# A four-stage transformer kernel on one core: the last addition's loads move into the stage before it, the shared expert's blocks change places, and the attention values get a semaphore of their own

## The chip, the cores and the metric

The kernel runs on one core of one Trainium2 chip. The metric is the device time of one execution in microseconds (us). Before the change it is 1948.74 us, the median of three runs (1946.56 to 1949.37).

## What is computed

The input `x` is 4 batches of 1024 tokens with 128 features. Two layers follow each other; each is attention and then a mixture of experts, both on the layer norm of `x`, and both added to `x`:

```
x = x + L0_attn(layernorm(x))   # 16 heads of 64, softclamp, causal
x = x + L0_ffn(layernorm(x))    # 8 experts, the best one of each token, relu, 512 wide
x = x + L1_attn(layernorm(x))   # 16 heads of 8, rotary, keys and values through a latent of 64;
                                # query page >= key page, pages of 32 tokens
x = x + L1_ffn(layernorm(x))    # 8 experts, 2 per token, swiglu, 352 wide, plus a shared swiglu expert
```

The change touches the last two. `L1_ffn` is

```
scores = softmax(xt @ gate_w.T);  topk_w, topk_i = top_k(scores, 2)
y = sum over the two chosen e of  topk_w * ((silu(xt @ w1[e]) * (xt @ w3[e])) @ w2[e])
y = y + (silu(x @ sw1) * (x @ sw3)) @ sw2          # the shared expert, 192 wide
```

## The kernel before

Everything is written out by hand: each engine has its own list of steps, and semaphores tie the lists together. `x` stays in SBUF for the whole run as 128 partitions by 32 tiles of 128 features; batch b owns tiles 8b to 8b+7. Stages follow one another. A stage is one or more blocks; at the end of a block each engine drains (a DRAIN instruction in its queue) and then all engines meet at a barrier.

**attention1** (line 1566) is the second layer's attention. It runs 16 units, one for each batch and group of four heads. A unit has 24 slots; in each of them TensorE (PE) computes scores of this unit, the product with the values for a chunk two slots behind, and the maxima of the scores of the units ahead (L1773). SP loads the queries, keys and values of unit u+2 at the start of unit u with `load_rows` (line 1058): nine DMAs for the queries and nine for the keys (L1068), each of 8 rows in SBUF, and last one DMA for the values (L1070) of 128 rows. There are three buffers. All 19 count on one semaphore of the buffer, `st_loaded`. In `pe_step`, at slot 15 of unit u, PE waits until `st_loaded` says that all 19 for unit u+2 have landed, since from there on it computes maxima of unit u+2. These maxima read the queries and keys; the values are first read in `pe_pv` (L1759) two units later.

**dispatch_last2** (line 2037) is the first block of the last stage, ffn1. It does two things side by side. One is the routing of the last batch: the heads are projected and added to `x`, the layer norm is taken (`dve_statistics` to `dve_normed`), the normed rows are transposed (`pe_turn`, L1431), copied to `xt_all` by ScalarE (L2136), multiplied with the gate (`pe_gating`, L1439), VectorE (DVE) chooses two experts per token (`dve_choose`, 11 steps), PE counts ranks (`pe_rank`, L1447 and L1449), DVE turns them to rows (`dve_ranks`, `dve_place`), and GpSimd (POOL) scatters 16 tiles of rows to `x_rows` (L1562). DVE then computes which expert each tile of rows belongs to (`tile_table`). The other is the shared expert of all 4096 tokens, in 8 blocks of 512 tokens. A block n is: `pe_up` (L2003, L2004: 4 products, each two matmul instructions), Silu on ScalarE (`act_up`, L2021), the product of the two halves on DVE (`dve_up`, L2028), `pe_down` (L2013) and the addition to `x` on DVE (`dve_down`, L2034). `h_ps` and `g_ps` are single buffers, and PE runs `pe_up` and `pe_down` of a block directly behind each other, so within a block PE waits for ScalarE and DVE. Blocks 6 and 7 need the last batch's `xt_all`. The order is written out: on PE block 0 stands ahead of the transposes, block 1 between the gate and the ranks, and blocks 2 to 7 after the ranks; on DVE block 0 stands ahead of the logits, block 1 ahead of the ranks, block 2 ahead of `tile_table`, and 3 to 7 behind it.

**expert_tiles** (line 2230) is the second block of ffn1: 71 tiles of 128 rows, each with its expert's weights. POOL writes each result to `y_entries` in DRAM with an indirect DMA (L2283). At its end POOL waits until all of these have landed, drains, and the barrier (L2391) follows.

**add_entries** (line 2418) is the third block. SP loads the two entries of each token back from `y_entries`, in 8 DMAs of 512 KB (4 batches, 2 choices, L2436), through a ring of four buffers. DVE multiplies each part with its weights (L2456, one instruction over 128x1024) and adds it to `x` (L2460, another one). ScalarE's queue stores each finished batch to the output (L2445), and waits for the four stores.

Of the kernel before, what the change touches and what calls it, by code (L numbers as in the profile page):

```python
# [7 lines left out]
ACT = mybir.ActivationFunctionType  # L8
# [8 lines left out]
P = 128  # L17
# [1012 lines left out]
class Projected:  # L1030
# [6 lines left out]
    def __init__(self, nc, kit, xt_all):  # L1037
# [12 lines left out]
        self.st_loaded = [nc.alloc_semaphore(name=f"a1_st_loaded{i}") for i in range(self.BUFS)]  # L1050

    STORES = 2 * PARTS + 1
    ST_DMAS = 2 * PARTS * PARTS + 1

    def all_semaphores(self):
        return self.stored + self.st_loaded

    def load_rows(self, sp, parts_dram, v_dram, n, b3):
# [11 lines left out]
        sp.dma_start(self.v_st[b3][:], of(of(v_dram, batch), quad)).then_inc(self.st_loaded[b3], 16)  # L1070
# [496 lines left out]
def attention1(nc, kit, sem, ident, parts_dram, v_dram, kept, out, scale, routes, routes_from):  # L1567
# [23 lines left out]
    with ExitStack() as ctx:  # L1591
# [158 lines left out]
        def pe_pv(pe, m, b3, i):  # L1750
# [286 lines left out]
def dispatch_last2(nc, kit, sem, tag, routes, starts_dram, x_rows, w_loads, weights, tile_expert, tile_source, shared):  # L2037
# [9 lines left out]
    with ExitStack() as ctx:  # L2047
# [20 lines left out]
        with nc.Block() as block:  # L2068
# [26 lines left out]
            def _(pe):  # L2095
# [11 lines left out]
                blocks(0, 1)  # L2107
                for half in range(2):
                    pe.wait_ge(attended, half + 1)
                    routes.pe_turn(pe, last, half, bank[half][:]).then_inc(turned, 1)  # L2110
                pe.wait_ge(xt_out, 2)
                routes.pe_gating(pe, last, bank[0][:]).then_inc(gated, 1)
                blocks(1, 2)
                routes.pe_rank(pe, last, bank[1][:]).then_inc(ranked, 1)
                blocks(2, BLOCKS)

            @block.scalar
            def _(act):
# [11 lines left out]
                blocks(0, 1)  # L2130
# [7 lines left out]
                blocks(1, BLOCKS)  # L2138
# [5 lines left out]
            def _(dve):  # L2144
# [62 lines left out]
                blocks(0, 1)  # L2207
# [5 lines left out]
                blocks(1, 2)  # L2213
# [5 lines left out]
                blocks(2, 3)  # L2219
# [3 lines left out]
                blocks(3, BLOCKS)  # L2223
# [6 lines left out]
def expert_tiles(nc, kit, sem, tag, ident, N, tile_expert, tile_source, wa_all, wb_all, NC, gated, biased, x_rows, y_entries):  # L2230
# [11 lines left out]
    with ExitStack() as ctx:  # L2242
# [175 lines left out]
def add_entries(nc, kit, sem, tag, x, weights, entries_dram, choices, out):  # L2418

    RING = 4  # L2420
    with ExitStack() as ctx:
        k = kit.scope(ctx)
        got = k.sb(f"{tag}_got", [P, RING, TILES, D])
        arrived = [sem(f"{tag}_arrived{i}") for i in range(RING)]
        added, stored = sem(f"{tag}_added"), sem(f"{tag}_stored")
        per_part = 1 if weights is None else 2
        parts = [(b, c) for b in range(BATCH) for c in range(choices)]

        with nc.Block() as block:

            @block.sync
            def _(sp):
                for n, (b, c) in enumerate(parts):
                    ge(sp, added, (n - RING + 1) * per_part)
                    first = (c * ALL_TILES + b * TILES) * P
# [212 lines left out]
```

## Time and profile before

| | us |
|---|---|
| median of three runs | 1948.74 |
| the profiled execution, as timed | 1950.35 |
| its span, from the first to the last instruction | 1948.6 |
| attention1 | about 1105 to 1669 |
| dispatch_last2 | 1669.9 to 1750.2 |
| expert_tiles of the last stage | 1750.9 to 1920.8 |
| add_entries, with the last store | 1920.9 to 1948.6 |

The profile is one execution. Times are microseconds from the start of the span. PE is TensorE's matmuls, PEld its weight loads, DVE VectorE, ACT ScalarE, POOL GpSimd, SP SyncE; a "q" behind a name (SPq, POOLq) is that engine's instruction queue. TensorE's granted clock is given as a share of 2.4 GHz: 1.00 is 2.4 GHz, 0.50 is 1.2 GHz. A row of the timeline merges like instructions that follow each other: its second number is their busy time together. What is in brackets is the idle time before it on that engine and who ended it.

### The profile page before, as it was taken

What the parts mean: (1) busy time and instruction counts of PE and PEld (TensorE: products, weight loads), DVE (VectorE), ACT (ScalarE), POOL (GpSimd) and SP (SyncE); (2) the same over time, 40 slices, a digit from 0 to 9 for tenths busy, and PEclk for the clock granted to TensorE, in tenths of its full rate; (3) what the DMA queues carried; (4) which work ended last, traced back from release to release, by engine and by line L of the source; (5) the groups of instructions that cost most, each with busy time, mean ns of one, the idle gap of its engine ahead of it and who ended that gap; (6) DMA issues with size and microseconds to landing.
All of it is one profiled execution on the core that took longest, in us unless ns stands there. A gap on an engine that the chain in (4) does not pass through costs nothing. (4 is left out here: it accounts for less than half of the span.)

```text
span 1948.6 us, 35568 instructions
## 1 busy us (share of the span) xinstructions
PE 1722.2 (88%) x12164; PEld 1027.3 (53%) x12164; DVE 1370.3 (70%) x2912; ACT 1221.0 (63%) x1720; POOL 508.2 (26%) x813
## 2 busy tenths in 40 slices
PE   5999999999999999993957499999999999669992
PEld 3556665665566555653953233344334333439992
DVE  6667777776877777774548688888888884346665
ACT  5888888878888887861654246656665667214441
POOL 1221121123122312121441112212512524223441
PEclk9999999999999999995988679999999999799996
DMA  5111111101111111103233513231311310312225
GB/s 179 53 36 39 39 38 37 38 25 48 39 39 36 50 29 33 36 24 137 62 87 119 182 32 61 37 57 32 78 37 43 71 32 15 126 32 57 60 60 142
DMA packets 101189, 115.66 MB, mean 59 GB/s; under 512 B 15467, under 2 KB 75212, under 8 KB 100397
## 3 DMA queue, kind: packets, MB, share of 16 engines
q1 hardware_dynamic: 90294, 98.12, 18.5%
q0 software_dynamic: 6592, 13.56, 2.1%
q10 hardware_dynamic: 4160, 2.10, 0.4%
q8 instruction: 86, 1.41, 0.3%
q14 instruction: 57, 0.47, 0.1%
HBM read 78.86 MB, written 34.41 MB: 58 GB/s over the span
## 5 line engine op out<-in xcount | busy, mean ns | idle before, releaser
L1723 ACT ACTIVATE a_p<-a_score 128x1024 f32<-128x1024 f32 (+3 forms) x384 | 302.8, 810 | 223.6 <-PE a_score L1745 217.1
L1849 DVE TENSOR_REDUCE a_mx<-a_misc 128x1 f32<-128x512 f32 (+3 forms) x768 | 380.0, 548 | 52.2 <-PE a_misc L1776 39.5
L306 ACT ACTIVATE a_p<-a_score 128x1024 f32<-128x1024 f32 (+3 forms) x384 | 292.7, 816 | 36.2 <-PE a_score L343 35.1
L248 POOL TENSOR_SCALAR_AFFINE_SELECT a_p<-a_p 128x256 f32<-128x256 f32 x256 | 126.0, 523 | 639.1 <-ACT a_p L324 639.1
L1773 PE MATMUL a_misc<-a_k,a_q 72*128 72x512 bf16 (+3 forms) x768 | 252.1, 349 | 33.6 <-DVE a_out L1967 20.7
L324 ACT ACTIVATE a_p<-a_p 128x2560 f32<-128x2560 f32 (+1 forms) x128 | 274.0, 2140 | 1.1
L362 PE MATMUL a_out<-a_p,a_v 128*64 128x512 f32 (+3 forms) x1536 | 268.9, 492 | 0.0
L343 PE MATMUL a_score<-a_q,a_k 64*128 64x512 f32 (+3 forms) x2304 | 266.4, 361 | 2.8 <-ACT a_p L306 1.5
L1745 PE MATMUL a_score<-a_q,a_k 128*128 128x512 bf16 (+3 forms) x768 | 234.5, 330 | 6.8 <-ACT a_p L1723 6.6
L343 PEld LDWEIGHTS a_score<-a_q,a_k 64*128 64x128 f32 x2304 | 185.0, 186 | 85.1 <-issue 40.8
L522 DVE TENSOR_TENSOR a_part<-a_part,a_p 128x1024 f32<-128x1024 f32 (+3 forms) x256 | 223.7, 874 | 7.5 <-ACT a_p L324 0.7
L1696 POOL TENSOR_SCALAR_AFFINE_SELECT a_p<-a_p 128x256 f32<-128x256 f32 x256 | 114.7, 451 | 385.8 <-ACT a_p L1723 384.9
L1773 PEld LDWEIGHTS a_misc<-a_k,a_q 72*128 72x128 bf16 x768 | 76.1, 99 | 212.1 <-DVE a_mx L1849 141.9
L362 PEld LDWEIGHTS a_out<-a_p,a_v 128*64 128x64 f32 x1536 | 101.7, 136 | 151.4 <-issue 140.7
L1759 PE MATMUL a_out<-a_p,a_v 128*16 128x512 f32 (+3 forms) x1536 | 163.4, 497 | 10.5 <-POOL a_p L1696 10.5
L2283 POOL DMA_INDIRECT f_y_entries<-e_ys,e_entry x110 | 110.3, 1003 | 173.3 <-ACT e_ys L2325 119.9
L494 DVE TENSOR_TENSOR a_q<-a_misc,a_q 128x512 fp32r<-128x512 f32 x64 | 44.2, 691 | 129.3 <-ACT a_q L267 129.3
L1776 PE MATMUL a_misc<-a_page_mask,a_identb 128*128 128x128 bf16 x512 | 117.2, 230 | 0.0
L528 DVE RECIPROCAL a_rsum<-a_misc 128x512 f32<-128x512 f32 x32 | 107.2, 3349 | 6.7 <-PE a_misc L415 6.7
L2299 PE MATMUL e_h<-e_xst,e_wa 128*128 128x128 f32 x738 | 105.2, 283 | 4.2 <-ACT e_xst L2333 3.0
L2312 PE MATMUL e_y<-e_wb,e_ht 128*128 128x128 f32 x738 | 101.2, 276 | 0.8 <-DVE e_ht L2371 0.5
L1745 PEld LDWEIGHTS a_score<-a_q,a_k 128*128 128x128 bf16 x768 | 72.7, 99 | 51.4 <-ACT a_p L1723 18.8
(300 smaller groups left out, 2607.9 us busy)
## 6 DMA issues: line engine op xcount, KB each, us to landing
a_xt<-xt SPq DMA_DIRECT2D x31, 512.0 KB
a_q<-qk_parts SPq DMA_DIRECT2D x144, 64.0 KB
a_k<-qk_parts SPq DMA_DIRECT2D x144, 64.0 KB
e_xs<-f_x_rows SPq DMA_DIRECT2D x110, 64.5 KB, 1.8
qk_parts<-p_part SPq DMA_DIRECT2D x24, 256.0 KB, 4.5
xt<-a_p SPq DMA_DIRECT2D x9, 512.0 KB, 3.6
a_w<-in_l_attn_w SPq DMA_DIRECT2D x32, 128.0 KB, 2.9
values<-xt_all SPq DMA_DIRECT2D x4, 1024.0 KB, 5.3
```

Source lines behind the costliest of these rows:

```text
L248: last = nc.gpsimd.affine_select(out=blk, in_=blk, compare_op=ALU.is_ge, fill=0.0, base=0, pattern=[[0, 2], [1, P]], channel_multiplier=-1)
L306: nc.scalar.activation(chunk_of(prob[p], c), score_ps[:, c % 2, :, 0:width], ACT.Tanh, scale=scale / clamp).then_inc(tanh_done, 1)
L324: nc.scalar.activation(prob[p][:, a:at + 2 * width], prob[p][:, a:at + 2 * width], ACT.Exp, scale=clamp).then_inc(exp_done, 1)
L343: last = nc.tensor.matmul(score_ps[:, i % 2, h, 0:width], k_hl[p][rows, of_k, j * P:(j + 1) * P], q_hl[p][rows, of_q, q0:q0 + width], star ...
L362: mm = nc.tensor.matmul(out_ps[h * DH:(h + 1) * DH, half, HALF - width:HALF], v[p][:, j, h * DH:(h + 1) * DH], chunk_of(prob[p], i)[:, h, ...
L522: ins = nc.vector.tensor_tensor(part[:, :, cols], a, b, ALU.add)
L1723: nc.scalar.activation(prob[s % RING][:, :, 0:width], score_ps[:, s % 2, :, 0:width], ACT.Exp, scale=scale).then_inc(exp_done, 1)
L1745: mm = nc.tensor.matmul(score_ps[:, s % 2, h2, 0:width], k_st[b3][:, h, j * P:(j + 1) * P], q_st[b3][:, h, q0:q0 + width], start=True, sto ...
L1759: mm = nc.tensor.matmul(out_ps[h * OUT_ROWS:h * OUT_ROWS + V_COLS, HALF - width:HALF], v_st[b3][:, j, h, :], prob[slot][:, h % 2, 0:width] ...
L1773: mm = nc.tensor.matmul(misc[:, bank, 0:keys], q_st[bn][0:ROWS, h, t * P:(t + 1) * P], k_st[bn][0:ROWS, h, key0:key0 + keys], start=True, ...
L1776: mm = nc.tensor.matmul(misc[:, bank, keys - P:keys], identb[:], page_mask[:], start=False, stop=True)
L1849: nc.vector.tensor_reduce(m[c][:, h, t:t + 1], misc[:, bank, 0:keys], AX_X, ALU.max).then_inc(free, 1)
```

## The change

Three things. In attention1 the values' DMA counts on a semaphore of its own, `v_loaded`; PE waits for it at the first chunk of a unit's product with the values, and the wait at slot 15 counts the 18 other DMAs.

In dispatch_last2 block 1 moves ahead of the transposes, block 2 between transposes and gate, block 3 between gate and ranks, and blocks 4 to 7 stand behind the ranks; on DVE blocks 0 to 2 stand ahead of the logits, 3 ahead of the ranks, 4 ahead of `tile_table`, 5 to 7 behind it.

The last addition becomes a class `Entries`. Its eight buffers (4 KB per partition each) are allocated ahead of expert_tiles. SP issues the eight loads at the end of its list in expert_tiles, after it has itself waited for the last scatters. In the last block DVE weighs and adds the first choice in one instruction per tile (128x128, 8 per batch), ScalarE weighs the second choice in place, one instruction per tile, and DVE adds it with one instruction over 128x1024. The stores are issued by SP.

```diff
-    ST_DMAS = 2 * PARTS * PARTS + 1
+    ST_DMAS = 2 * PARTS * PARTS
...
-        sp.dma_start(self.v_st[b3][:], of(of(v_dram, batch), quad)).then_inc(self.st_loaded[b3], 16)
+        sp.dma_start(self.v_st[b3][:], of(of(v_dram, batch), quad)).then_inc(self.v_loaded[b3], 16)
...
             if j == 0:
                 ge(pe, out_evac[1 - half], m + half)
+                if half == 0:
+                    pe.wait_ge(kept.v_loaded[b3], 16 * (m // BUFS + 1))
...
@@ dispatch_last2, PE
-                blocks(0, 1)
+                blocks(0, 2)
                 for half in range(2):
                     pe.wait_ge(attended, half + 1)
                     routes.pe_turn(pe, last, half, bank[half][:]).then_inc(turned, 1)
+                blocks(2, 3)
                 pe.wait_ge(xt_out, 2)
                 routes.pe_gating(pe, last, bank[0][:]).then_inc(gated, 1)
-                blocks(1, 2)
+                blocks(3, 4)
                 routes.pe_rank(pe, last, bank[1][:]).then_inc(ranked, 1)
-                blocks(2, BLOCKS)
+                blocks(4, BLOCKS)
...
@@ dispatch_last2, ScalarE: blocks(0, 1) becomes (0, 2), blocks(1, BLOCKS) becomes (2, BLOCKS)
@@ dispatch_last2, DVE
-                blocks(0, 1)
+                blocks(0, 3)
                 dve.wait_ge(gated, 1)
...
-                blocks(1, 2)
+                blocks(3, 4)
                 dve.wait_ge(ranked, 1)
...
-                blocks(2, 3)
+                blocks(4, 5)
                 tile_table()
...
-                blocks(3, BLOCKS)
+                blocks(5, BLOCKS)
...
@@ expert_tiles
                 steps(sp, sp_step)
+                if load_entries is not None:
+                    for r in range(XS):
+                        sp.wait_ge(stored[r], 16 * ((N + XS - 1 - r) // XS))
+                    load_entries(sp)
...
@@ add_entries becomes class Entries
+    def load(self, sp):
+        for b, c in self.parts:
+            at = (c * ALL_TILES + b * TILES) * P
+            sp.dma_start(self.got[b][c][:], self.entries_dram[at:at + SEQ, :].rearrange("(t p) d -> p t d", p=P))\
+                .then_inc(self.arrived[b, c], 16)
...
             @block.sync
+                for b in range(BATCH):
+                    sp.wait_ge(self.added, b + 1)
+                    sp.dma_start(out[b].rearrange("(t p) d -> p t d", p=P), x[:, b * TILES:(b + 1) * TILES, :])\
+                        .then_inc(self.stored, 16)
+                sp.wait_ge(self.stored, 16 * BATCH)
...
             @block.scalar
+                for b in range(BATCH):
+                    act.wait_ge(self.arrived[b, 1], 16)
+                    for t in range(TILES):
+                        at = ALL_TILES + b * TILES + t
+                        nc.scalar.activation(got[b][1][:, t, :], got[b][1][:, t, :], ACT.Copy, scale=weights[:, at:at + 1])\
+                            .then_inc(self.weighed, 1)
...
             @block.vector
+                for b in range(BATCH):
+                    dve.wait_ge(self.arrived[b, 0], 16)
+                    for t in range(TILES):
+                        at = b * TILES + t
+                        nc.vector.scalar_tensor_tensor(x[:, at, :], got[b][0][:, t, :], weights[:, at:at + 1], x[:, at, :],
+                                                       ALU.mult, ALU.add).then_inc(self.first_added, 1)
+                    dve.wait_ge(self.first_added, (b + 1) * TILES)
+                    dve.wait_ge(self.weighed, (b + 1) * TILES)
                     to = x[:, b * TILES:(b + 1) * TILES, :]
-                    nc.vector.tensor_tensor(to, to, part, ALU.add).then_inc(added, 1)
+                    nc.vector.tensor_tensor(to, to, got[b][1][:], ALU.add).then_inc(self.added, 1)
```

## Rows read from the trace of the kernel before

**Rows 1.** The page: busy us of each engine, share of the span, instructions.
```profile
PE 1722.2 (88%) x12164; PEld 1027.3 (53%) x12164; DVE 1370.3 (70%) x2912; ACT 1221.0 (63%) x1720; POOL 508.2 (26%) x813
```
**Rows 2.** Waits, 1100 to 1670: who waited for whom: us in total, times, longest.
```profile
PE a_misc L1773 <- DMA a_v<-values: 5.1, 4, 2.1
```
**Rows 3.** Windows, attention1: us, busy (count) per engine, PEclk, DMA share, GB/s.
```profile
1187.00:1188.00 1.00, 0.21 (x4) 0.00 (x0) 0.32 (x2) 0.35 (x1) 0.00 (x0) 1.00 0.52 70
1188.00:1189.00 1.00, 0.00 (x0) 0.00 (x0) 0.00 (x0) 0.00 (x0) 0.00 (x0) 1.00 0.26 72
```
**Rows 4.** Timeline of dispatch_last2: start us, us, engine line op out<-in.
```profile
1681.76 3.78 PE L2013 MATMUL es_y<-es_w,es_ht 96*128 96x128 f32 x16 [3.76 <-DVE es_ht L2028]
1685.34 1.88 PE L1431 MATMUL d_bank<-ident,d_xn 128*128 128x128 f32 x8
1687.90 1.95 PE L1439 MATMUL d_bank<-r_gate,xt_all 128*128 128x8 f32 x16 [0.68 <-ACT xt_all L2136]
1692.71 0.23 DVE L1530 TENSOR_TENSOR r_one<-r_number,r_first 128x64 bf16<-128x64 f32 x1
1700.64 0.97 POOL L1562 DMA_INDIRECT f_x_rows<-d_xn,r_rows_of  x1 [35.90 <-DVE r_rows_of L1552]
1706.11 0.69 DVE L2034 TENSOR_TENSOR x<-x,es_y 128x512 f32<-128x512 f32 x1 [2.14 <-PE es_y L2013]
1708.02 8.36 SPq L2083 DMA_DIRECT2D f_x_rows<-d_blank  x8
1715.98 3.79 PE L2013 MATMUL es_y<-es_w,es_ht 96*128 96x128 f32 x16 [6.47 <-DVE es_ht L2028]
1720.29 0.97 POOL L1562 DMA_INDIRECT f_x_rows<-d_xn,r_rows_of  x1 [0.31 <-issue]
1732.26 2.05 PE L2013 MATMUL es_y<-es_w,es_ht 96*128 96x128 f32 x16 [1.40 <-DVE es_ht L2028]
1735.01 1.02 PE L2004 MATMUL es_g<-xt_all,es_w 128*96 128x512 f32 x2
1739.15 2.05 PE L2013 MATMUL es_y<-es_w,es_ht 96*128 96x128 f32 x16 [1.40 <-DVE es_ht L2028]
```
**Rows 5.** Windows of dispatch_last2, columns as in rows 3.
```profile
1686.00:1687.00 1.00, 1.00 (x6) 0.85 (x4) 0.27 (x1) 0.57 (x1) 0.00 (x0) 0.50 0.97 249
1687.00:1688.00 1.00, 0.32 (x3) 0.11 (x1) 0.00 (x0) 0.76 (x3) 0.00 (x0) 0.97 0.04 7
1691.00:1692.00 1.00, 1.00 (x2) 0.32 (x2) 0.86 (x5) 0.00 (x0) 0.00 (x0) 0.50 0.00 0
1699.00:1700.00 1.00, 1.00 (x8) 0.47 (x5) 0.93 (x5) 0.00 (x0) 0.00 (x0) 1.00 0.00 0
```
**Rows 6.** Barrier after expert_tiles, line L2391: op xcount: duration ns min/median/max, first and last start.
```profile
L2391 POOLq DRAIN  x2: 3240/4546/5853, 1007.0 to 1914.8; - x2
```
**Rows 7.** Timeline of SP's queue: issues of 512 KB loads.
```profile
1920.92 1.02 SPq L2436 DMA_DIRECT2D add_got<-f_y_entries  x2
1922.92 1.56 SPq L2436 DMA_DIRECT2D add_got<-f_y_entries  x1
1013.48 3.02 SPq L1122 DMA_DIRECT2D p_rest<-f_y_entries  x1
```
**Rows 8.** Tile add_got: duration ns min/median/max, first and last start; landing times.
```profile
L2460 DVE TENSOR_TENSOR x<-x,add_got x8: 1224/1225/1227, 1926.0 to 1942.7; 128x1024 f32<-128x1024 f32 x8
DMA to landing us min/median/max: 3.8/5.3/8.0
```
**Rows 9.** Windows of add_entries, columns as in rows 3.
```profile
1920.00:1922.00 2.00, 0.00 (x0) 0.00 (x0) 0.00 (x0) 0.00 (x0) 0.00 (x0) 0.50 0.00 1
1926.00:1928.00 2.00, 0.00 (x0) 0.00 (x0) 2.00 (x2) 0.00 (x0) 0.00 (x0) 0.50 1.11 290
```
**Rows 10.** Timeline: instructions over 128x128 on DVE and ScalarE.
```profile
1678.23 0.61 DVE L1489 TENSOR_SCALAR d_xn<-x,r_mv,r_rstd 128x128 f32<-128x128 f32 x2
985.24 1.14 ACT L2341 ACTIVATE e_ht<-e_h,e_wa 128x128 f32<-128x128 f32 x4 [0.60 <-PE e_h L2299]
```

More of the change, by code:

```diff
@@ L1050, in __init__ @@
         self.st_loaded = [nc.alloc_semaphore(name=f"a1_st_loaded{i}") for i in range(self.BUFS)]
+        self.v_loaded = [nc.alloc_semaphore(name=f"a1_v_loaded{i}") for i in range(self.BUFS)]
     STORES = 2 * PARTS + 1
-    ST_DMAS = 2 * PARTS * PARTS + 1
+    ST_DMAS = 2 * PARTS * PARTS
     def all_semaphores(self):
-        return self.stored + self.st_loaded
+        return self.stored + self.st_loaded + self.v_loaded
     def load_rows(self, sp, parts_dram, v_dram, n, b3):
@@ L2415, in _, with __init__, add @@
                 steps(dve, dve_step)
[L2418 to L2427, printed above, removed]
+class Entries:
+    def __init__(self, nc, kit, sem, tag, entries_dram):
+        self.nc, self.entries_dram = nc, entries_dram
+        self.parts = [(b, c) for b in range(BATCH) for c in range(2)]
+        self.got = [[kit.sb(f"{tag}_got{b}{c}", [P, TILES, D]) for c in range(2)] for b in range(BATCH)]
+        self.arrived = {(b, c): sem(f"{tag}_arrived{b}{c}") for b, c in self.parts}
+        self.first_added, self.weighed, self.added, self.stored = \
+            (sem(f"{tag}_{n}") for n in ("first_added", "weighed", "added", "stored"))
+    def load(self, sp):
[3 more added lines that the diff above has]
+                .then_inc(self.arrived[b, c], 16)
+    def add(self, x, weights, out):
+        nc, got = self.nc, self.got
         with nc.Block() as block:
@@ L2440, in _ @@
+                sp.wait_ge(self.stored, 16 * BATCH)
             @block.scalar
             def _(act):
-                if out is not None:
-                    for b in range(BATCH):
-                        act.wait_ge(added, (b + 1) * choices * per_part)
-                        act.dma_start(out[b].rearrange("(t p) d -> p t d", p=P), x[:, b * TILES:(b + 1) * TILES, :])\
-                            .then_inc(stored, 16)
-                    act.wait_ge(stored, 16 * BATCH)
+                for b in range(BATCH):
[4 more added lines that the diff above has]
+                            .then_inc(self.weighed, 1)
@@ L2499, in ffn1 @@
                            tile_expert, tile_source, shared)
[L2500 to L2501 removed]
+        entries = Entries(nc, k, sem, "add1", y_entries)
+        expert_tiles(nc, k, sem, "e1", ident, N, tile_expert, tile_source, wa_all, wb_all, NC, True, False, x_rows, y_entries,
+                     entries.load)
+        entries.add(x, weights, out)
 def transformer_kernel(nc, x_in, l0_attn_w, gate0, gate0_bias, starts0, numbers0, wa_0, wb_0,
```

23 lines of the change are left out of this document (4 added, 19 removed).

## The prediction

> **What bounds the kernel now.** I read the page first: no engine is busy for the whole span, PE at 88% comes nearest [rows 1], so each stage has to be read for itself. The change touches three places, and for each I looked for what ends last there: the waits of attention1, the timeline and clock of dispatch_last2, and the end of expert_tiles with the block behind it. In attention1 PE works almost without a gap, and some of its few long waits are for the values' DMA [rows 2]. In dispatch_last2 PE's chain of blocks and routing steps ends last: blocks 6 and 7 follow each other at 1739.15 - 1732.26 = 6.89 us per block [rows 4], although DVE and ScalarE are mostly idle, because `pe_up` and `pe_down` wait for each other through those two. In the last block DVE is the bound: 16 instructions of 1.22 us without a gap (the eight additions are in [rows 8]; the eight multiplications of L2456 take the same), 1924.7 to 1943.96. Ahead of it stand 6.1 us in which only POOL's drain runs, 1914.8 to 1920.7 [rows 6].
>
> **Values' semaphore.** Four of the 16 units find PE waiting at slot 15 for the values, 5.1 us together, the longest 2.1 [rows 2]. The windows show one: PE, DVE and ScalarE all run dry within 1187 and stay so through 1188 (2.0 us for PE), while the DMA engines finish at about 70 GB/s with half of them or fewer at work (shares 0.52 and 0.26) [rows 3]. The queries and keys land in 8 rows each and, by the share of 0.52, keep half of the engines busy; the values, in 128 rows, are spread over all. Behind the last keys those same eight engines still have half of the 256 KB to bring: 128 KB at 70 GB/s is 1.8 us, an estimate from the windows. Without the values in the wait PE goes on up to 1.8 us sooner. The two short waits vanish, of the two long ones (2.0 and 2.1) some 0.3 each stays: 5.1 - 0.6 = 4.5 us saved. The wait that is added, at a unit's first product with the values, is for a load issued nearly two units (some 60 us) before; it costs nothing. What is queued behind it is all of PE, so if the cover were gone it would cost what the old wait does. What is late next is the last key DMA. Bounds: 2 us (if landing is spread otherwise) and the whole 5.1; that it is nothing is a rival.
>
> **Blocks between routing steps.** Up to the start of `pe_down` of block 0 at 1681.76 nothing changes: PE waits 3.76 us there for DVE, which is at the layer norm [rows 4], and DVE's order is the same up to that point. From there I walked PE's list. Before, it runs transposes, waits 0.68 us for ScalarE's copies of `xt_all`, and does the gate products, 16 in 1.95 us [rows 4]. The clock, at half after the wait (0.50 in 1686 to 1687), comes back at 1687.0, and is at half again at 1691 to 1692, after the gap and the small gate products, so that most of block 1's `pe_up` runs at 1.2 GHz [rows 5]. After the change `pe_up` of block 1 follows `pe_down` of block 0 at once, the transposes stand behind block 1, and their copies are hidden behind block 2's `pe_up` (3.45 us against the two copies). That removes the 0.68 us wait. Block 1's `pe_up` is 8 instructions, two in 1.02 us where they overlap and one per 0.43 us at full clock [rows 4], and twice that at half; its first 1.6 us lie ahead of 1687.0, and I take it that the clock then stays up, as it does through the dense blocks (1.00 at 1699) [rows 5]: it ends at 1689.65. Steps: `pe_down` 1 from 1691.15 to 1692.95 (the same gap of 1.4 to 1.5 us for ScalarE and DVE [rows 4]); transposes to 1694.05 (eight in 1.88 us at half clock [rows 4], so about 1.1 at full); `pe_up` 2 to 1697.5; `pe_down` 2 from 1699.0 to 1700.8; gate to 1702.6; `pe_up` 3 to 1706.05. DVE has chosen 3.1 us after the gate products (1692.94 against 1689.85 in [rows 4]), at 1705.8, so the second half of block 3's product is at 1706.8 to 1707.5; `pe_down` 3 to 1709.3; ranks to 1710.1; `pe_up` 4 to 1713.55; `pe_down` 4 from 1715.0. DVE's addition of that block starts 2.09 us later, at 1717.1. In the profile the addition of block 2, behind which `tile_table` starts, is at 1706.11 [rows 4]. The table makes PE wait 6.47 us ahead of the next `pe_down` [rows 4], before and after alike. After 1717.1 there are two blocks fewer than after 1706.11: 2 x 6.89 = 13.78. So the stage ends (1717.1 - 1706.11) - 13.78 = 2.8 us sooner. The scatters start with the ranks at about 1711.5 instead of 1700.64 [rows 4]; 16 of them take 20.6 us (to 1721.26 now), to 1732, with landing and drain 1735, and SP's writes of the blank tails (8.36 us behind the table's first step [rows 4]) end near 1728. The stage ends at about 1747, so both are covered by some 12 us. Bounds: nothing (the clock falls elsewhere) and 4.5.
>
> **The loads inside the tiles' block.** The last scatters have landed at 1914.8, when POOL begins its drain of 5.85 us; after 39 scatters instead of 71 it took 3.24 [rows 6], so about 0.083 us for each. The drain stays, and the barrier cannot open ahead of 1920.8. SP now issues loads from 1914.8 on, beside it: 6.1 us sooner. But SP must have issued all eight before it joins the barrier. The rows show what that costs. Of four issues one behind another the first two take 1.02 us together, the fourth alone 1.56 [rows 7]; the first starts at 1920.92 and the fourth ends at 1924.48. Data flow from about 1.05 us after the first issue at 280 to 290 GB/s [rows 9], 1.83 us for 512 KB. At 1924.48 that is (3.56 - 1.05) / 1.83 = 1.4 loads moved, so 2.6 loads wait in the queue when the fourth issue gets through. I take this as the queue's room. The eighth then gets through when 5.4 have moved: 1.05 + 5.4 x 1.83 = 10.9 us after 1914.8, at 1925.7. With SP's own drain and the barrier, together 0.3, DVE and ScalarE start at 1926.0, some 5 us later than they could. The data is then no longer the bound: the eighth load lands at about 1914.8 + 1.05 + 8 x 1.83 + 0.9 = 1931.4 (0.9 is what the shortest landing of 3.8 [rows 8] leaves).
>
> The Trainium skill says otherwise on this point: "DMA: Bandwidth & Descriptors", "Issuing engines are not separate DMA queues", calls the time that an issue takes on the sequencer usually small relative to the DMA itself. By that SP would be at the barrier ahead of POOL's drain, and the sum would be 5 us better, the first rival below. The fourth issue's 1.56 us against 1.83 us of data speaks against it.
>
> **The addition itself.** Before, a batch costs DVE 2 x (1.22 + 1.22) less some overlap, 19.24 / 4 = 4.81 us. After: 8 instructions over 128x128, with the trace's nearest row the normalisation per tile, two in 0.61 at 0.34 each, so one per 0.27 [rows 10]: 2.2 us; and one addition over 128x1024, 1.24 with its waits [rows 8]. That is 3.48 for a batch, 13.9 for four. Least: 1.22 / 8 = 0.15 per instruction, 9.8 for four. ScalarE's 8 per batch are 2.15 us (four in 1.14 at 0.37, one per 0.26 [rows 10]), hidden beside DVE's 2.2. DVE ends at 1926.0 + 13.9 = 1939.9 instead of 1943.96: 4.1 us sooner. Batch 3's second part is weighed from 1933 on at the latest, DVE wants it at 1938.6. The last store goes out just behind DVE and takes the 4.6 us to the end of the span that it takes now (1943.96 to 1948.6), on SP's queue as on ScalarE's, since the loads are through by then. Six more semaphores to clear there, and three elsewhere, are one range each, free.
>
> **Sum.** 4.5 + 2.8 + 4.1 = 11.4 us off the span of 1948.6 (the execution itself was timed 1950.35; the median is 1948.74, and I carry the difference over to it): 1948.7 - 11.4 = 1937.3.
>
> **Rivals.** (1) SP's issues don't hold the barrier: DVE starts at 1921, and is then paced by the loads; the eighth at 1931.4, weighed by 1933.5, added by 1934.7. Tail 9.3 sooner, 1932.1. For it: in the profile SP issued four without any earlier load landing. Chance 0.13. (2) The queue is slower: an issue in another block took 3.02 us [rows 7]. Five at that behind the first three (1.96) is 17.1 us, DVE starts at 1932.2, the tail is 2.1 later, 1943.5. Chance 0.12. (3) In attention1 the stall only changes its name: the last keys land as late as the values, since all share one queue. Then 1941.8. Against it are the shares of 0.52 and 0.26 [rows 3]. Chance 0.12. (4) The reordering gives nothing, the clock falling in another block: 1940.1. Chance 0.06. (5) Slower than before: an issue behind a full queue waits for a whole landing, 5.3 us in the median [rows 8]. Five of them and 1.96 are 28.5 us, DVE starts at 1943.6, ends at 1957.5, 13.5 later; less 7.3 from the other two it is 1954.9. The whole turns slower once DVE starts 11.4 us later than forecast, at 1937.4, which is an issue time of 4.1 us each; the 1.56 us seen speaks against it. Chance 0.03. (6) The edits do not do what they are written for: the stalls and the order are worth nothing, the tail is as now or as in (2), 1948.7 to 1950.8, within 0.2% of before. Chance 0.05.
>
> **How the numbers follow.** The forecast has 0.49. Its own terms reach from 2 + 0 + 2.5 to 5.1 + 4.5 + 6. For 8 in 10 I take in rivals 1 to 4: 1931 to 1944. A measurement of this kernel tells about 0.2% (3.9 us) from no change; 1944.8 is that bound. Faster by more: 0.88 (forecast, 1, 3, 4 and most of 2); within: 0.08; slower: 0.04.
>
> **What would show it.** No wait of PE for a_v; PE waits of at most 0.3 us for a_k at slot 15. dispatch_last2 shorter by 2.8 us, the clock up through block 1, POOL's scatters from about 1711 less the shift of attention1. POOL's drain still near 5.9 us. Eight issues of SP stretching over 10.9 us, the last four near 1.8 each, and the first DVE instruction of the last block right after the eighth, not after POOL's drain; if it starts with the drain's end, rival 1 holds. The prediction is wrong at its root if expert_tiles or the first layer changes length.

## The result and the profile after

The kernel after runs in 1942.81 us (median of 15 runs, 1936.63 to 1947.83), the kernel before, run beside it, in 1948.74 us. The ratio is 0.9968, with an interval of 0.9955 to 0.9982: 6.2 us less, between 3.5 and 8.8. The forecast was 11.4 us less. The direction held, and the gain is about half of what was forecast.

| us | before | after | forecast for the difference |
|---|---|---|---|
| attention1, first maxima to last product with the values | 558.0 | 552.8 | -4.5 |
| dispatch_last2, to the first load of a tile | 81.0 | 81.6 | -2.8 |
| expert_tiles, to the issue of the last scatter | 161.3 | 161.9 | 0 |
| tail, from there to the end of the span | 36.3 | 32.6 | -4.1 |
| span | 1948.6 | 1942.0 | -11.4 |

Taken at its word this table says that attention1 gave 5.2 us and the new order of the blocks nothing. The experiments below say otherwise: this column of stages is one execution, and only the row of the tail is the same in every one. Even what lies ahead of attention1, which the change does not touch, ends at 1105.9 us before and at 1107.0 after, and between 1105.9 and 1117.0 in the 13 traces of this case.

First the page of the kernel after (busy us, share of the span, instructions; then the granted clock in 40 slices). PE has as many instructions as in [rows 1] and is busy as long; DVE has 5.4 us less, ScalarE 8.6 us more, mostly the weighing that has moved to it.

```profile
PE 1723.3 (89%) x12164; PEld 1029.1 (53%) x12164; DVE 1364.9 (70%) x2932; ACT 1229.6 (63%) x1752; POOL 507.7 (26%) x813
...
PEclk9999999999999999996988679999999999789996
```

In attention1 the wait of [rows 2] has gone. The only wait of PE for a load at slot 15 is now for keys. Waits of the kernel after, 1100 to 1670 (us in total, times, longest):

```profile
PE a_misc L1776 <- DMA a_k<-qk_parts: 0.6, 1, 0.6
```

dispatch_last2 is read from PE's timeline (start, us, what it did, in brackets the idle time before it). The kernel after:

```profile
1677.86 3.79 PE L2016 MATMUL es_y<-es_w,es_ht 96*128 96x128 f32 x16 [3.76 <-DVE es_ht L2031]
1681.43 1.92 PE L2006 MATMUL es_h<-xt_all,es_w 128*96 128x512 f32 x2
...
1687.40 2.05 PE L2016 MATMUL es_y<-es_w,es_ht 96*128 96x128 f32 x16 [1.40 <-DVE es_ht L2031]
1689.29 1.04 PE L1432 MATMUL d_bank<-ident,d_xn 128*128 128x128 f32 x8
...
1695.16 2.11 PE L2016 MATMUL es_y<-es_w,es_ht 96*128 96x128 f32 x16 [1.40 <-DVE es_ht L2031]
1697.07 3.42 PE L1440 MATMUL d_bank<-r_gate,xt_all 128*128 128x8 f32 x16
1700.34 2.00 PE L2006 MATMUL es_h<-xt_all,es_w 128*96 128x512 f32 x2
...
1707.13 2.05 PE L2016 MATMUL es_y<-es_w,es_ht 96*128 96x128 f32 x16 [1.40 <-DVE es_ht L2031]
...
1726.64 3.78 PE L2016 MATMUL es_y<-es_w,es_ht 96*128 96x128 f32 x16 [6.46 <-DVE es_ht L2031]
```

And the clock just there, in windows (us, busy and count of PE, PEld, DVE, ACT, POOL, then PEclk, DMA share, GB/s):

```profile
1695.00:1696.00 1.00, 0.84 (x7) 0.84 (x8) 0.11 (x1) 0.00 (x0) 0.00 (x0) 1.00 0.00 0
1696.00:1697.00 1.00, 1.00 (x11) 1.00 (x11) 0.00 (x0) 0.00 (x0) 0.00 (x0) 1.00 0.00 0
1697.00:1698.00 1.00, 1.00 (x8) 1.00 (x7) 0.69 (x1) 0.00 (x0) 0.00 (x0) 0.51 0.00 0
1698.00:1699.00 1.00, 1.00 (x6) 1.00 (x7) 0.00 (x0) 0.00 (x0) 0.00 (x0) 0.50 0.00 0
```

Everything starts 3.9 us earlier than in the profile before (`pe_down` of block 0 at 1677.86 instead of 1681.76 [rows 4]). With that taken off, the walk of the prediction put `pe_down` of blocks 1 and 2 at 1687.25 and 1695.1; they start at 1687.40 and 1695.16. The 0.68 us wait at the copies is gone, block 1 runs at full clock. Then, at 1697, where the gate products begin, the granted clock falls to 0.50 and stays there until 1703.9, without an idle time of PE ahead of it: the 16 products take 3.42 us instead of 1.95, the first half of block 3's `pe_up` twice its time. `pe_down` of block 3 starts at 1707.13, where the walk has at the latest 1703.6. From there on the walk holds again, 3.5 us late, and that is nearly the whole difference between the forecast stage (78.2) and the measured one (81.6).

The tail, in the timeline of the kernel after:

```profile
1909.44 0.97 POOL L2289 DMA_INDIRECT f_y_entries<-e_ys,e_entry  x1 [0.47 <-ACT e_ys L2331]
1911.82 11.21 SPq L2443 DMA_DIRECT2D add_got<-f_y_entries  x8
1923.44 9.50 ACT L2464 ACTIVATE add_got<-add_got,f_weights 128x128 f32<-128x128 f32 x32 [14.28 <-PEq L2397]
1923.47 2.19 DVE L2473 SCALAR_TENSOR_TENSOR x<-add_got,f_weights,x 128x128 f32<-128x128 f32 x8 [15.60 <-PEq L2397]
1926.04 1.23 DVE L2478 TENSOR_TENSOR x<-x,add_got 128x1024 f32<-128x1024 f32 x1 [0.37 <-ACT add_got L2464]
...
1936.12 1.22 DVE L2478 TENSOR_TENSOR x<-x,add_got 128x1024 f32<-128x1024 f32 x1
```

The barrier's line L2397 and the issues (duration ns min/median/max, first and last start):

```profile
L2397 POOLq DRAIN  x2: 3240/4546/5853, 1007.1 to 1912.0; - x2
L2397 SPq DRAIN  x2: 123/123/123, 993.6 to 1923.1; - x2
L2443 SPq DMA_DIRECT2D add_got<-f_y_entries x8: 392/1695/2007, 1911.8 to 1921.0; - x8
```

POOL's drain is as long as before (5.85 us, [rows 6]) and is through at 1917.9. Nobody else has anything to do, and yet DVE starts at 1923.47: SP's queue has issues until 1923.03, and its own drain stands at 1923.1. The brackets name a semaphore of the barrier on PE's queue as what ended DVE's wait; that is the last step of the barrier, not the engine that it waited for.

### The profile page after: what moved, and what is told of

Same layout as the page of the kernel before. It is cut to its first block and busy times, and to the rows that moved or that the text cites. A ratio compares the mean times of both kernels' runs of the same rounds, so it can differ in the third digit from the quotient of the medians.

```text
span 1942.0 us, 35641 instructions
## 1 busy us (share of the span) xinstructions
PE 1723.3 (89%) x12164; PEld 1029.1 (53%) x12164; DVE 1364.9 (70%) x2932; ACT 1229.6 (63%) x1752; POOL 507.7 (26%) x813
## 5 line engine op out<-in xcount | busy, mean ns | idle before, releaser
L306 ACT ACTIVATE a_p<-a_score 128x1024 f32<-128x1024 f32 (+3 forms) x384 | 292.6, 816 | 36.3 <-PE a_score L343 35.2
L1762 PE MATMUL a_out<-a_p,a_v 128*16 128x512 f32 (+3 forms) x1536 | 162.6, 495 | 10.6 <-POOL a_p L1697 10.4
```

What stands on the lines that cost most here:

```text
L306: nc.scalar.activation(chunk_of(prob[p], c), score_ps[:, c % 2, :, 0:width], ACT.Tanh, scale=scale / clamp).then_inc(tanh_done, 1)
L1762: mm = nc.tensor.matmul(out_ps[h * OUT_ROWS:h * OUT_ROWS + V_COLS, HALF - width:HALF], v_st[b3][:, j, h, :], prob[slot][:, h % 2, 0:width] ...
```

## The experiments

The experiments of one group share the runs of the kernel before; ratios are against those. "Stage" is dispatch_last2, "tail" the last scatter's issue to the end.

### One part alone

Three kernels with one part of the change each on the kernel before, and one, the change without its new order of the blocks.

a1, only the values' semaphore:

```diff
-    ST_DMAS = 2 * PARTS * PARTS + 1
+    ST_DMAS = 2 * PARTS * PARTS
...
-        sp.dma_start(self.v_st[b3][:], of(of(v_dram, batch), quad)).then_inc(self.st_loaded[b3], 16)
+        sp.dma_start(self.v_st[b3][:], of(of(v_dram, batch), quad)).then_inc(self.v_loaded[b3], 16)
```

> The kernel before with the values' own semaphore alone. Theory: in the changed kernel attention1 ran from 1107.0 to 1659.6 (first maxima to last product with the values), 5.3 us less than before, and only this edit touches it. Alone it should shorten attention1 from 557.9 to about 552.6 us, leave all other stages, and the median should fall by about 5 us. Rival (the stage's length varies by some us from run to run, and the wait's end only passes to the last key DMA): attention1 anywhere between 553 and 558, median gain under 2 us.

Measured: 1950.11 us against 1949.89, ratio 1.0 (0.9986 to 1.0015), which is a gain of at most 2.7 us. attention1 took 555.7 us, not the 552.6 of the theory, and PE waited 0.7 us, for keys: what the rival had.

a2, only the order of the blocks (dispatch_last2 of the kernel after in the kernel before):

> The kernel before with the shared expert's blocks in the new order alone. Theory: the new order gives nothing, because TensorE's clock falls to half around the gate products wherever they stand; in the changed kernel it was at 0.50 from 1697.0 to 1703.4, the 16 gate products took 3.42 us instead of 1.95, and dispatch_last2 took 81.6 us against 81.0. So again 81 to 82 us here, median within 1 us of before. Rival (where the clock falls is chance of that one execution, and my walk through PE's list holds when it stays up): 78.2 us, median 2.8 us less.

Measured: ratio 0.9985 (0.9972 to 0.9997), 2.9 us less, as by the rival. But in its trace the stage takes 81.7 us, not less than before, with the clock down at the gate products as above. Its waits for the values are

```profile
PE a_misc L1773 <- DMA a_v<-values: 2.9, 2, 1.7
```

where the profile before, with the same attention1, has 5.1 us [rows 2].

a3, only the last addition (the kernel after with the old order and the old semaphore):

> The kernel before with the last addition changed alone. Theory: SP's eight issues (11.2 us in the changed kernel) hold the barrier past POOL's drain of 5.85 us; DVE starts 11.6 us after the last scatters have landed, works 13.9 us, the last store ends 4.6 us later: 30.1 us in all against 33.8, so 3.5 us less, all of it behind expert_tiles. Rival (the gain of the changed kernel's tail is smaller, since loads and drain disturb each other): POOL's drain longer than 5.9 us, tail above 32 us.

Measured: ratio 0.9977 (0.9962 to 0.9993), 4.5 us less (expected 3.5); tail 32.5 us instead of 36.3. Its attention1, again the old one, waits

```profile
PE a_misc L1773 <- DMA a_v<-values: 0.2, 1, 0.2
```

a4, the change with the old order of the blocks, so the first and third part together:

> The changed kernel with the blocks put back in the old order (values and entries stay). Theory: the two gains add up, 5.3 + 3.5 = 8.8 us less than before, 0.5 to 1 us better than the changed kernel; dispatch_last2 81.0 us. Rival (the order is worth 2.8 us on the average of runs): 2 to 3 us slower than the changed kernel.

Measured: ratio 0.9972 (0.9957 to 0.9988), 5.5 us less (expected 8.8); no wait of PE for values or keys, tail 32.4 us, and a stage of 83.3 us, the longest of all. Its median is 0.9 us above that of the kernel after, between what the theory and the rival had.

What follows: the tail's gain is in every trace. The wait for the values, which I took from one execution as 5.1 us, is 5.1, 2.9 and 0.2 us in three executions with the same code of attention1. The parts add up to 0 + 2.9 + 4.5 = 7.4 us, against the 6.2 of the whole. For the order of the blocks the two timed comparisons give 2.9 us (a2) and 0.0004 of the time, 0.8 us (after against a4): with intervals of some 2.5 and 4 us to either side, the second one across two groups of runs, that says a gain of a few us at most.

### The loads split

b1, on the kernel after: four of the eight loads are issued inside the tiles' block, the other four behind the barrier.

```diff
             @block.sync
+                self.load(sp, 4, 8)
                 for b in range(BATCH):
                     sp.wait_ge(self.added, b + 1)
```

> The changed kernel with four of the eight loads issued in the tiles' block and four as the first thing of the last block. Theory (SP's issues behind a full queue hold the barrier): the barrier now opens with POOL's drain, 6.0 us after the last scatters have landed instead of 11.5; then the loads are the bound (the eighth lands some 16.6 us after the scatters, weighed 2.2 us later, added 1.2 us later), so 20 us to DVE's end instead of 25.4: the tail is 5 us shorter than the changed kernel's, and the median too. Rival (the data were late in any case, the barrier's wait cost nothing): within 1 us of the changed kernel.

Measured: ratio 0.9956 (0.9938 to 0.9975), tail 27.5 us instead of 32.6. DVE starts with the end of POOL's drain:

```profile
1911.61 11.07 SPq L2443 DMA_DIRECT2D add_got<-f_y_entries  x8
1917.93 2.19 DVE L2474 SCALAR_TENSOR_TENSOR x<-add_got,f_weights,x 128x128 f32<-128x128 f32 x8 [10.27 <-PEq L2397]
...
1924.74 2.44 ACT L2465 ACTIVATE add_got<-add_got,f_weights 128x128 f32<-128x128 f32 x8 [1.42 <-DMA add_got<-f_y_entries]
```

The same eight issues on the same queue take SP the same 11 us. Only they no longer stand ahead of the barrier, and 5.1 us of the tail come back at once. So it was the issuing, and nothing of POOL's or DVE's, that held the block. The tail is 32.4 to 32.6 us in all six traces with eight loads ahead of the barrier, and 27.5 to 27.8 in the three with four. The timings cannot size the step so well: 8.6 us less than before here, 6.2 for the kernel after, in two groups of runs, with intervals of 3.6 and 2.6 us to either side. ScalarE now waits for the loads (3.0 us at three parts): they are what is late next. The trace of b1 shows besides that the fall of the clock at the gate products is not there in every execution of this order (timeline, PE):

```profile
1699.09 2.05 PE L2016 MATMUL es_y<-es_w,es_ht 96*128 96x128 f32 x16 [1.40 <-DVE es_ht L2031]
1700.98 1.85 PE L1440 MATMUL d_bank<-r_gate,xt_all 128*128 128x8 f32 x16
...
1707.74 2.05 PE L2016 MATMUL es_y<-es_w,es_ht 96*128 96x128 f32 x16 [1.40 <-DVE es_ht L2031]
```

dispatch_last2 is the same code as in the kernel after; here it starts 0.2 us later than in the profile before, the walk has the gate products at 1701.0, and the stage is 77.8 us, where the walk, made for a clock that stays up, has 78.2.

### The gate products one block later

b3, on the kernel after: blocks 2 and 3 stand between transposes and gate, block 4 between gate and ranks (on DVE in the same way). It asks whether the fall belongs to the gate products.

```diff
-                blocks(2, 3)
+                blocks(2, 4)
                 pe.wait_ge(xt_out, 2)
                 routes.pe_gating(pe, last, bank[0][:]).then_inc(gated, 1)
-                blocks(3, 4)
+                blocks(4, 5)
```

> The changed kernel with the gate products behind block 3 instead of block 2, the ranks behind block 4, and DVE's order to match. In two executions of the new order the clock fell 31 us after the stage's begin, where the gate products start. Theory (the small gate products bring it down): it now stays up there, through block 3's first half, and falls at about 38 to 39 us. Rival (what precedes brings it down, or its rhythm is its own): it falls at 31 us again, with block 3's products at half clock. dispatch_last2 about 81.6 us by both.

Measured, one execution: 1945.93 us, beside 1947.25 for the kernel before. The gate products take 1.85 us, the clock falls neither there nor at the place where they stood, and the stage is 78.0 us. With b1 in view that tells little: the fall also stays away where nothing is moved. Whether it belongs to the gate products this run leaves open; c1, below, has such a fall at its transposes and none at its gate products.

### The clock kept up

b2, on the kernel after: PE multiplies something that nobody reads while it waits for DVE in blocks 0 and 5.

```diff
+        IDLE = {0: 4, 5: 7}
...
                         shared.pe_up(pe, n)
+                        for _ in range(IDLE.get(n, 0)):
+                            nc.tensor.matmul(idle_ps[:], shared.w1[:, 0:P], routes.xt_all[:, 0:HALF], start=True, stop=True)
                         shared.pe_down(pe, n)
```

> The changed kernel with products whose result nobody reads, in the two long waits of TensorE in dispatch_last2: 4 of 128x512 between the two halves of block 0 and 7 in block 5. Theory (the falls of the clock behind TensorE's waits are what the stage loses): no fall in the two places, each saves 1.7 us in the product behind it and about 0.9 in the next one, 5 us together, dispatch_last2 76.5 instead of 81.6 us. Rival (TensorE only arrives earlier at other waits for DVE and ScalarE, or the clock falls in another place instead): 80 us or more.

Measured: 1935.87 us, ratio 0.9937 (0.9913 to 0.9961), stage 74.2 us. Timeline, PE:

```profile
1675.62 3.60 PE L2106 MATMUL d_idle<-xt_all,es_w 128*128 128x512 f32 x8
1679.49 2.05 PE L2016 MATMUL es_y<-es_w,es_ht 96*128 96x128 f32 x16 [0.28 <-DVE es_ht L2031]
...
1696.03 1.85 PE L1440 MATMUL d_bank<-r_gate,xt_all 128*128 128x8 f32 x16
...
1715.67 6.17 PE L2106 MATMUL d_idle<-xt_all,es_w 128*128 128x512 f32 x14
1722.29 2.05 PE L2016 MATMUL es_y<-es_w,es_ht 96*128 96x128 f32 x16 [0.44 <-DVE es_ht L2031]
```

Nothing of the chain is shorter in instructions; DVE is waited for just as long. `pe_down` behind each wait takes 2.05 us instead of 3.79 and 3.78, and the `pe_up` behind them is at full clock too. The waits of 3.76 and 6.46 us thus cost more than they last. From `pe_down` behind the wait to the next `pe_down` the kernel after takes 9.54 and 9.05 us (1677.86 to 1687.40, 1726.64 to 1735.69), b2 6.89 and 6.88: 2.7 and 2.2 us come behind the waits, PE being at half clock (2.5 and 2.0 against b1, which has no other fall). The stage is 7.4 us shorter than in the kernel after, and not 5 as expected: 3.3 more are the fall at the gate products, which this trace does not have, and 0.8 goes the other way ahead of block 0. Whether the idle products have to do with the missing fall is not shown: b1 lacks it without them, and c1 below has one with them. That was in [rows 4] (3.78 and 3.79 against 2.05) and I had walked through it as given.

### Everything of a unit waited for, and the values twice

b4, on the kernel before: the values are loaded a second time, to a buffer that nobody reads, behind the first, and slot 15 waits for both.

```diff
-    ST_DMAS = 2 * PARTS * PARTS + 1
+    ST_DMAS = 2 * PARTS * PARTS + 2
...
+        sp.dma_start(self.v_again[b3][:], of(of(v_dram, batch), quad)).then_inc(self.st_loaded[b3], 16)
```

> The kernel before with the values loaded a second time into tiles that nobody reads, behind the first and on the same semaphore. Theory (what is waited for at slot 15 is the values' half on the eight engines that also carry queries and keys, 128 KB at 70 GB/s): each landing is 1.8 us later, so that all waits that were there grow by 1.8 us and units that had less than that to spare join them: more than four waits, 10 us or more together on TensorE. Rival (the values land on idle engines, beside the keys): waits as in the three executions with the shared semaphore, 0.2 to 5.1 us.

Measured, one execution: 1946.8 us, beside 1947.25 for the kernel before, and

```profile
PE a_misc L1775 <- DMA a_vx<-values: 3.0, 2, 2.6
```

This is a miss. If PE stood close to the landing in many units, everything landing later by the time of another load would have made many of them wait. Two of the 16 did. So in most units PE comes to slot 15 well behind the loads. The semaphore's updates in the trace of the kernel before say the same: in the ten units in which PE does not wait it arrives 1.0 to 9.2 us behind the last landing. How many units wait depends on the execution; what makes one early or late was not found.

### The best version, and what is late next in it

c1, b1 and b2 together:

> The kernel after, with the loads split (four issued inside the tiles' block, four behind the barrier) and the products that nobody reads in PE's two long waits of dispatch_last2 (4 in block 0, 7 in block 5). Theory: the two gains lie in different stages and add up. Tail (start of the last scatter's issue to the end of the span) 27.5 us instead of 32.6, dispatch_last2 74.2 us instead of 77.8 to 81.7; the time 5.1 + 3.6 to 7.4 below the kernel after: 1930.3 to 1934.1 us. Rival: the gain in dispatch_last2 is given back later, since the clock or the DMA queue of expert_tiles starts in another state; then expert_tiles is longer than 161.9 and the time is about 1937.

Measured: 1935.79 us against 1954.19 for the kernel before beside it, ratio 0.9903 (0.9875 to 0.9932). Tail 27.6 us, stage 75.1 us, expert_tiles 160.9: the two gains add up, and nothing is given back. The time itself lies 1.7 us above what was expected, with the kernel before 5.5 us above its first median; by the ratio it is 1948.74 x 0.9903 = 1929.8 us. In attention1 PE waits longer for keys than in the kernel after:

```profile
PE a_misc L1776 <- DMA a_k<-qk_parts: 3.5, 4, 1.4
```

One of these waits shows what the prediction had to estimate, since keys and values now count on different semaphores (PE's timeline, then SP's issue of the same unit's values, its time to landing, and the windows):

```profile
1222.54 0.23 PE L1776 MATMUL a_misc<-a_k,a_q 72*128 72x128 bf16 x1 [1.16 <-DMA a_k<-qk_parts]
...
1211.09 0.34 SPq L1071 DMA_DIRECT2D a_v<-values  x1
...
DMA to landing us min/median/max: 12.0/12.0/12.0
...
1221.00:1222.00 1.00, 0.38 (x4) 0.00 (x0) 0.49 (x2) 0.52 (x1) 0.00 (x0) 1.00 0.51 76
1222.00:1223.00 1.00, 0.46 (x5) 0.33 (x6) 0.14 (x1) 0.00 (x0) 0.00 (x0) 1.00 0.22 70
```

PE goes on at 1222.54, as soon as the last keys are there; the values land at 1223.1, only 0.6 us later. And the shares of 0.51 and 0.22 at 70 to 76 GB/s, which the prediction took for the values' half alone [rows 3], stand here while PE waits for keys.

c2, c1 without POOL's drain at the end of the tiles' block (POOL still waits for its scatters):

```diff
-        with nc.Block() as block:
+        with nc.Block(no_gpsimd_drain=load_entries is not None) as block:
```

> c1 without POOL's drain at the end of the tiles' block (the waits on the scatters' semaphores stay). Theory: in c1 the drain hides the first loads, and what is late next is the loads themselves: DVE can start some 4 us after the scatters have landed instead of 6.2, but the eighth load lands 16.6 us after them (1.05 + 8 x 1.83 + 0.9), its weighing (2.2), the addition (1.2) and the store (4.6) follow: 24.6 us, against some 25.1 in c1. Gain 0 to 0.5 us, not measurable. Rival: the drain is still the bound, the tail is 2 us or more shorter (25.5 us or less).

Measured: ratio 0.9908 (0.988 to 0.9937), the same as c1; tail 27.8 us, stage 73.3 us. Timeline, start of the last block:

```profile
1908.61 11.41 SPq L2447 DMA_DIRECT2D add_got<-f_y_entries  x8
1912.60 2.19 DVE L2478 SCALAR_TENSOR_TENSOR x<-add_got,f_weights,x 128x128 f32<-128x128 f32 x8 [7.94 <-PEq L2401]
1914.02 2.44 ACT L2469 ACTIVATE add_got<-add_got,f_weights 128x128 f32<-128x128 f32 x8 [8.07 <-DMA add_got<-f_y_entries]
...
1925.60 2.45 ACT L2469 ACTIVATE add_got<-add_got,f_weights 128x128 f32<-128x128 f32 x8 [1.07 <-DMA add_got<-f_y_entries]
```

DVE starts 4.0 us behind SP's first issue instead of 6.3, and waits again at once, every batch for ScalarE and ScalarE every time for its load. The drain has not gone: POOL has one of 5.86 us at 1912.51, now behind the barrier, where nobody waits for it. In c1 it was hidden behind the loads, and moving it gives nothing. The loads, at the 290 GB/s of [rows 9], pace what is left. Its waits for keys are the longest seen (waits, attention1):

```profile
PE a_misc L1776 <- DMA a_k<-qk_parts: 3.7, 5, 1.5
```

c3, the kernel after with the old order of the blocks and with the same kind of products, in blocks 0 and 3 (`IDLE = {0: 4, 3: 7}`):

> The kernel after with the old order of the blocks (as a4) and the same products that nobody reads, 4 in block 0 and 7 in block 3, which is the one that waits behind the table. It measures what the order is worth where the clock is kept up. By the walk through PE's list all that the new order then saves is the wait of 0.68 us for the copies of the transposed rows: dispatch_last2 74.9 us, against 74.2 in b2. If the old order has a fall of the clock of its own at the transposes and gate products, whatever is done in the waits, it is 77 to 79 us. If the new order is worth its 2.8 us by itself, 77.

Measured: 1941.61 us, ratio 0.9932 (0.991 to 0.9954), stage 76.4 us. That is between what was expected for the order's whole gain (77) and for the wait of 0.68 us alone (74.9). Timeline, PE:

```profile
1683.74 2.05 PE L2016 MATMUL es_y<-es_w,es_ht 96*128 96x128 f32 x16 [0.33 <-DVE es_ht L2031]
1687.40 1.95 PE L1440 MATMUL d_bank<-r_gate,xt_all 128*128 128x8 f32 x16 [0.73 <-ACT xt_all L2143]
1695.96 2.05 PE L2016 MATMUL es_y<-es_w,es_ht 96*128 96x128 f32 x16 [1.40 <-DVE es_ht L2031]
```

The clock falls once, behind the gate products: from the gate's start to `pe_down` of block 1 are 8.56 us. c1 has a fall of the same length, at its transposes. From `pe_down` of block 0 to that of block 5 c3 takes 45.5 us, c1 44.5 and b2, without a fall, 42.8. So with one fall each, in one trace each, the new order is worth 1.0 us, the wait of 0.73 us and little more; the rest of what it can give is the fall of the clock that it avoids, when it does.

## Why the prediction was right, and where it was too large

The direction held and the time lies in the range, but of the three terms only the third came out at its size, and it makes up 3.7 of the 6.2 us.

**What bounds the kernel.** The steps that would end last were named rightly: the last key DMA once the values are out of the wait, PE's chain in dispatch_last2, SP's issues at the end. How little later than the keys the values land was not seen.

**Values' semaphore, forecast 4.5 us, bounds 2 and 5.1.** Two steps of this term failed. The first is "Behind the last keys those same eight engines still have half of the 256 KB to bring", put at 1.8 us. In the nine kernels with separate semaphores the updates of both can be read in the traces: in 144 units the values land 0.5 us behind the last queries or keys in the median, 0.3 to 1.9 over all. So the rival of the stall that only changes its name, at 12 in 100, was right in the main. The second is "Four of the 16 units find PE waiting at slot 15 for the values, 5.1 us together", taken as what every execution pays: with the shared semaphore three executions have waits of 5.1, 2.9 and 0.2 us, 2.7 in the mean. With the own semaphore nine have waits for keys of 0.6, 0.7, 0, 0.7, 0.6, 0.2, 3.5, 3.7 and 1.6 us, 1.3 in the mean. That leaves 1.4 us, by two means of numbers that scatter more than that. A second way agrees: had PE had to wait for the values too, it would have waited 1.3 us more in the kernel after, and 0.1 to 3.6, 1.5 in the mean, in the nine traces (the values' landing less PE's arrival, where that is positive). a1's measured ratio of 1.0 allows between a loss of 2.9 and a gain of 2.7. The lower bound of 2 us did not reach what happened.

The 5.2 us by which attention1 is shorter in the trace after are therefore for the most part not the edit's. With the values' semaphore attention1 took 547.4 to 556.1 us in nine executions (552.8 in the mean), without it 552.0 to 558.0 in three (555.7). What spreads them is in the traces: TensorE's clock is at 0.50 for 42.3 to 57.6 us of attention1. If half of that time and PE's waits for these loads are taken off, all 13 traces come to 525.4 to 527.5 us. By that reckoning the pair before and after differs by 4.5 us of waits, of which the edit explains 1.3, and by 0.9 us of clock.

**Blocks between routing steps, forecast 2.8, bounds 0 and 4.5.** The walk is right to 0.2 us at the instructions compared above as long as the clock is as assumed, and to 0.4 us for the stage: b1 takes 77.8 us, 78.2 by the walk. The step that failed is "I take it that the clock then stays up, as it does through the dense blocks", which the walk extends to the gate products. In the kernel after and in a2 it fell at the gate products, in b1 and b3 it did not. The stage of the new order is 81.6, 81.7 and 77.8 us in three executions (80.4 in the mean), that of the old one 81.0, 81.0, 81.4, 83.3 and 79.3 in five (81.2). By the traces the order is worth 0.8 us (and 1.0 in c1 against c3), by the timings 0.8 (after against a4) to 2.9 (a2); of all these only a2's interval, 0.6 to 5.5 us, leaves out zero. What most of the forecast stood on was the second fall of the old order, behind its gate products [rows 5]. That is no fixed cost either: from the gate's start to `pe_down` of block 1 before, a1, a3 and c3 take 8.6 us and a4 10.2, but b4, with the same order, 6.9. So five of six traces of the old order have a fall there, and three of six of the new one have a fall outside the two long waits (after, a2, c1; not b1, b2, c2). The stage varies ahead of block 0 too: from its start to that `pe_down` 11.7 to 12.7 us in the 13 traces, the head projection's 16 products taking 2.77 to 3.78. That the clock falls in another block was a rival with 6 in 100; it is what the profiled execution shows, and two of the four traces of this code and of b3. The rival was priced far too low.

**The loads inside the tiles' block, and the addition, forecast 4.1.** Right, at 3.7 to 3.9 us in the traces (36.3, 36.3 and 36.5 to 32.6, 32.5 and 32.4) and 4.5 in a3's time. Each step stands in the lines: SP's eight issues were put at 10.9 us and take 11.21, the last ones 1.7 to 2.0 us each; DVE starts 11.65 us behind the first issue, forecast 11.2; it works 1923.47 to 1937.34, 13.9 us as forecast, with one instruction over 128x128 per 0.27 us; ScalarE's 32 take 9.50 us and make DVE wait for 0.37. Rival 1, that the issues don't hold the barrier, is excluded by this and by b1. POOL's drain stayed at 5.85 us. Where the Trainium skill ("DMA: Bandwidth & Descriptors", "Issuing engines are not separate DMA queues") calls the issue time usually small relative to the DMA, this trace has 11.21 us of issuing for loads that land 7.3 us after their issue in the median, and b1 shows that the issuing costs 5.1 us of the tail where a barrier stands behind it.

**Sum.** 1.4 + 0.8 + 3.7 = 5.9 us from the traces, against 6.2 measured, whose interval is 3.5 to 8.8. That they agree so closely is luck: the first two terms are differences of means that scatter by more than their size. The two terms that came out of differences of a few us in one execution were each read as if every execution had them; the term that came out of a structure of the program (who issues what ahead of which barrier) was right to 10%.

## What to carry to other kernels

A wait or a fall of the clock that is in the trace of one execution is one draw: before it becomes a term of a sum, find it in a second execution, or keep zero among its bounds. The issues of large loads ahead of a barrier cost here what the queue took to accept them; issue there only as many as the queue takes without delay, and the rest behind the barrier. The two long waits of TensorE cost more than they lasted, and products that nobody reads, placed in them, got back 2.0 to 2.7 us per wait here. Before a DMA is taken out of a wait, find out how much later it lands than the ones that stay: here it was 0.5 us.

## What the runs showed of the hardware

- Eight 512 KB loads issued one behind another by SP were accepted in 0.39, 0.58, 1.02 and 1.80 us, and the other four in 1.7 to 2.0 us each (kernel after); 512 KB move in 1.8 us at the 290 GB/s of [rows 9].
- The granted clock of the same code falls at different places in different executions: for 6.8 us from the gate products on in the kernel after and in a2, not there in b1, b3, b2 and c2, for 3.4 us at the transposes in c1. In attention1, behind its first 50 us, there is one stretch of 3.4 us at half clock in a4 and b2, there are two in b3, b4 and c2, four in before, after, a3 and c1, five in a1, a2 and c3, six in b1. With the longer stretches at its two ends and PE's waits for loads they account for all but 2.1 of the 10.6 us by which the length of attention1 differs between the traces. What makes the clock fall there was not found.
- The values' DMA (256 KB to 128 rows), issued last, landed 0.5 us in the median behind the last of the 18 query and key DMAs (8 rows each) issued ahead of it, in 144 units of nine kernels.
- POOL's drain was 5.85 us behind 71 indirect DMAs and did not grow or shrink when SP's loads ran beside it.
